# Norm statistics of layers 2 to 4 on ScalarE instead of VectorE and GpSimd

**Profiler page.** How to read it: one execution, slowest core, us unless ns; L and a number is a source line. 1 busy time by engine, 2 the same in 40 slices (tenths; PEclk the granted TensorE clock), 3 DMA queues, 4 the chain that set the end, 5 groups by cost and what they waited for, 6 DMA issues and landing times.

```text
span 296.7 us, 8273 instructions
## 1 busy us (share of the span) xinstructions
PE 286.2 (96%) x3230; PEld 230.3 (78%) x3230; DVE 207.7 (70%) x436; ACT 153.4 (52%) x279; POOL 102.3 (34%) x193
## 2 busy tenths in 40 slices
PE   8889989999999999999899999999999999999995
PEld 6778857776887767868677766788778889898994
DVE  4948979889989488587777846784687655554631
ACT  3421543746445865753857676657636553624120
POOL 7433021377208715916912404352431301110000
PEclk9999999999999999999999999999999999999999
DMA  4567630159401500510613526334550013001321
GB/s 119 178 174 226 218 103 16 39 136 275 110 3 53 162 2 4 169 46 6 174 40 90 158 65 178 122 106 113 146 146 4 3 35 108 2 0 38 106 73 71
DMA packets 32302, 28.33 MB, mean 95 GB/s; under 512 B 4280, under 2 KB 30816, under 8 KB 32264
## 3 DMA queue, kind: packets, MB, share of 16 engines
q1 hardware_dynamic: 31176, 27.31, 31.5%
q10 hardware_dynamic: 1088, 0.49, 0.6%
HBM read 8.68 MB, written 2.12 MB: 36 GB/s over the span
## 4 chain that ended last, share of the span: by engine, by line
PE 76%; POOL 7%; DVE 6%; DMA 4%; issue 3%; ACT 2%; ACTq 1%; SPq 1%; POOLq 0%; DVEq 0%
PE m_ps L1316 12%; PE o_ps L1257 9%; PE o_ps L1419 8%; PE m_ps L1323 5%; PE t_ps L1385 5%; PE m_ps L1441 5%; PE s_ps L1344 5%; PE m_ps L1453 4%; PE s_ps L1353 3%; POOL swapped L855 3%; PE t_ps L1390 3%; DVE neg_max L1130 3%; PE m_ps L1479 2%; PE m_ps L1470 2%; POOL turned L859 2%
## 5 line engine op out<-in xcount | busy, mean ns | idle before, releaser
L978 ACT ACTIVATE prob<-t_ps,lift 128x512 f32<-128x512 f32 x128 | 83.5, 685 | 55.4 <-DVE t_ps L1138 25.8
L1130 DVE TENSOR_REDUCE neg_max<-s_ps 128x2 f32<-128x512 f32 x96 | 62.0, 680 | 10.0 <-PE s_ps L1344 9.4
L1257 PE MATMUL o_ps<-idle_bf 128*128 128x104 bf16 x792 | 60.9, 209 | 0.0
L1257 PEld LDWEIGHTS o_ps<-idle_bf 128*128 128x128 bf16 x792 | 49.1, 98 | 7.4 <-issue 2.1
L1316 PE MATMUL m_ps<-xn,w_sb 128*128 128x256 f32 x192 | 45.7, 383 | 0.0
L1316 PEld LDWEIGHTS m_ps<-xn,w_sb 128*128 128x128 f32 x192 | 34.9, 190 | 4.6 <-DVE res L1161 0.2
L1419 PE MATMUL o_ps<-prob,v_sb 128*32 128x256 f32 (+2 forms) x768 | 35.6, 312 | 1.0 <-ACT prob L978 1.0
L1385 PE MATMUL t_ps<-q_st,k_st 98*128 98x256 bf16 x192 | 35.1, 274 | 1.3 <-DMA q_st<-max_t 1.2
L1344 PE MATMUL s_ps<-k_st,q_st 96*128 96x256 bf16 x192 | 35.6, 273 | 0.6 <-DMA k_st<-low 0.4
L1419 PEld LDWEIGHTS o_ps<-prob,v_sb 128*32 128x32 f32 x768 | 18.3, 109 | 11.3 <-issue 6.4
L833 POOL TENSOR_TENSOR low<-rest,mid 128x512 bf16<-128x512 f32 x16 | 18.5, 1160 | 17.7 <-ACT mid L865 17.7
(11 more groups left out here) (116 smaller groups left out, 446.5 us busy)
## 6 DMA issues: line engine op xcount, KB each, us to landing
q_st<-high SPq DMA_DIRECT2D x24, 128.0 KB
k_st<-high SPq DMA_DIRECT2D x24, 128.0 KB, 2.4
w_sb<-in_w SPq DMA_DIRECT2D x3, 768.0 KB, 4.9
q_st<-mid SPq DMA_DIRECT2D x16, 128.0 KB
k_st<-mid SPq DMA_DIRECT2D x16, 128.0 KB, 2.4
bias_kq<-bias_dram SPq DMA_DIRECT2D x1, 1536.0 KB, 9.0
x_in<-in_x SPq DMA_DIRECT2D x4, 256.0 KB, 3.5
q_st<-low SPq DMA_DIRECT2D x8, 128.0 KB
```

The lines of the kernel that those rows point to most:

```text
L978: nc.scalar.activation(prob[(n - 1) % NPROB][:], t_ps[(n - 1) % 2][:, :], ACT.Exp, scale=SCALE, bias=lift[:]).then_inc(exp_done, 1)
L1130: v.tensor_reduce(out=neg_max[turn_of(u) % 2][:, :, j if la == 0 else head(j)], in_=s_ps[(n - 1) % 2][:, :].rearrange("p (q k) -> p q k", ...
L1257: mm(o_ps[pair % 2][:, 512 - FILL_COLS:512], idle_bf[:], idle_bf[:, 0:FILL_COLS], start=False, stop=True, skip_group_check=True)
```

**Timings so far.**

| quantity | value |
|---|---|
| median time | 297.84 us (297.7 to 301.53, 3 runs) |
| profiled execution: time / span | 298.6 us / 296.7 us |
| TensorE matmul busy | 286.2 us (96%), 3230 instructions, 792 of them fillers |
| VectorE busy | 207.7 us (70%) |
| ScalarE busy | 153.4 us (52%) |
| GpSimd busy | 102.3 us (34%) |
| granted TensorE clock | 1.0 in every slice |
| chain that ended last | PE 76%, POOL 7%, DVE 6%, DMA 4%, issue 3%, ACT 2% |

**Computes.**

```python
def _gn(v, G=32, eps=1e-05):
    B_, H_, W_, C_ = v.shape
    g = v.reshape(B_, H_, W_, G, C_ // G)
    m = jnp.mean(g, axis=(1, 2, 4), keepdims=True)
    s = jnp.var(g, axis=(1, 2, 4), keepdims=True)
    return ((g - m) / jnp.sqrt(s + eps)).reshape(v.shape)
...
x = x + _L0_conv_ref(_gn(x), ...)   # 8 heads, relative position bias
x = x + _L1_conv_ref(_gn(x), ...)   # 16 heads, rotary positions
x = x + _L2_conv_ref(_gn(x), ...)   # 16 heads, chunks of 64 tokens and the chunk before
x = x + _L3_conv_ref(_gn(x), ...)   # attention along rows and along columns
```

**Change tried.** For each gn_stats item of layers 2 to 4 (twelve items) ScalarE makes the mean as the sum under Copy scaled by 1/256, and the mean square as the sum under Square scaled by 1/16, for each of the two channel halves. The full results of these four calls go to a bf16 tile that nothing reads. VectorE's bn_stats and bn_aggr, and GpSimd's two steps that turned a variance into a mean square, are gone. The tables of positions, offsets and fillers (TIMES, BIAS_ROWS, LOAD_AT, LAGS, FILLS) hold new values throughout; positions are in arbitrary units. The fillers in FILLS add up to 792 before and 805 after, 42 further ones at the start being in both.

Of the tables, the offsets of gn_stats, gn_mean, gn_rstd and gn_apply:

```diff
-    "vector": {... "gn_apply": -160.961, "gn_mean": -4.974, "gn_stats": -50.023, ...},
+    "vector": {... "gn_apply": -7.571, "gn_mean": 20.682, "gn_stats": 407.353, ...},
-    "scalar": {... "gn_apply": -41.393, "gn_stats": -392.547, ...},
+    "scalar": {... "gn_apply": 164.035, "gn_stats": 88.483, ...},
-    "gpsimd": {"gn_rstd": -25.868, "gn_stats": 144.46, ...},
+    "gpsimd": {"gn_rstd": 40.706, ...},
```

The rest of the diff, whole:

```diff
@@ -476,7 +480,7 @@
         x_sq = [sb(f"x_sq{i}", [P, TT, C]) for i in range(2)]
         group_sums = [sb(f"group_sums{i}", [P, TT, 2, NGROUP]) for i in range(2)]
         xn = [sb(f"xn{i}", [P, CT, TOK]) for i in range(2)]
-        stat6 = sb("stat6", [P, CT, 6])
+        summed = sb("summed", [P, 2 * CT, TOK], BF16)
         mean_var = sb("mean_var", [P, CT, 2])
         group_stats = [sb(f"group_stat{b}", [P, 2, NGROUP]) for b in range(NB)]
         mean_sq = sb("mean_sq", [P, NGROUP])
@@ -813,10 +817,6 @@
                         pool.wait_ge(big_done, TT)
                         pool.memset(k_ones(2), TWO_ONES).then_inc(k_ones_done, 1)
                         pool.wait_ge(k_ones_done, 2)
-                if kind == "gn_stats" and la > 0:
-                    pool.wait_ge(aggregated, n_stats1[item])
-                    pool_then_own(pool.tensor_tensor(mean_sq1[:], mean_var[:, :, 0], mean_var[:, :, 0], ALU.mult))
-                    pool.tensor_tensor(mean_var[:, :, 1], mean_var[:, :, 1], mean_sq1[:], ALU.add).then_inc(stats_done, 1)
                 if kind == "split1" and la == 1:
                     g = item[2]
                     pool.wait_ge(high_done, n_split1[item])
@@ -886,6 +886,18 @@
                     if b >= 2:
                         act.wait_ge(sums_done, 2 * (b - 1))
                     nc.scalar.activation(x_sq[b % 2][:], x_in[b][:], ACT.Square).then_inc(squared, 1)
+                if kind == "gn_stats" and la > 0:
+                    act.wait_ge(*((res0_done, b + 1) if la == 1 else (res_done, n_out1[("out", unit(la - 1, b))])))
+                    if n_stats1[item] > 1:
+                        earlier = [i for i in ORDER if i[0] == "gn_stats" and layer_of(i[1]) > 0][n_stats1[item] - 2][1]
+                        act.wait_ge(misc_ready, misc_filled(("gn_mean", earlier)))
+                        act.wait_ge(stats_done, n_stats1[item] - 1)
+                    for ct in range(CT):
+                        nc.scalar.activation(summed[:, 2 * ct], res[b][:, ct, :], ACT.Copy, scale=1.0 / TOK,
+                                             accum_out=mean_var[:, ct, 0:1])
+                        ins = nc.scalar.activation(summed[:, 2 * ct + 1], res[b][:, ct, :], ACT.Square, scale=1.0 / TOK ** 0.5,
+                                                   accum_out=mean_var[:, ct, 1:2])
+                    ins.then_inc(stats_done, 1)
                 if kind == "gn_apply" and la > 0:
                     act.wait_ge(shift_done, n_apply1[item])
                     if n_apply[item] > 2:
@@ -1034,17 +1046,6 @@
                     dve.wait_ge(squared, b + 1)
                     v.tensor_reduce(out=sums[:, :, 1, :], in_=x_sq[b % 2][:].rearrange("p t (g c) -> p t g c", c=GROUP),
                                     axis=AX.X, op=ALU.add).then_inc(sums_done, 1)
-                if kind == "gn_stats" and la > 0:
-                    dve.wait_ge(*((res0_done, b + 1) if la == 1 else (res_done, n_out1[("out", unit(la - 1, b))])))
-                    if n_stats1[item] > 1:
-                        before = [i for i in ORDER if i[0] == "gn_stats" and layer_of(i[1]) > 0][n_stats1[item] - 2][1]
-                        dve.wait_ge(misc_ready, misc_filled(("gn_mean", before)))
-                    for ct in range(CT):
-                        ins = v.bn_stats(stat6[:, ct, :], res[b][:, ct, :])
-                    then_own(ins)
-                    for ct in range(CT):
-                        ins = v.bn_aggr(mean_var[:, ct, :], stat6[:, ct, :])
-                    ins.then_inc(aggregated, 1)
                 if kind == "gn_mean":
                     n = NGROUP if la == 0 else CT
                     dve.wait_ge(misc_ready, misc_filled(item))
```

More of the change, by code:

```diff
@@ L226 @@
 TIMES = {
[L227 to L238, removed]
@@ L239 @@
-    "proj": {0: [218.36, 309.19, 309.2], 1: [681.29, 709.47, 752.92], 2: [1691.37, 1894.87, 2028.53],
[11 rows of a table removed]
-    "scores": {0: [1091.66, 1214.95, 1215.76, 1228.63, 1405.89, 1462.44, 1535.88, 1536.2],
[15 rows of a table removed]
-    "max_parts": {0: [1261.72, 1654.27], 1: [2323.39, 3011.62], 2: [3612.58, 4457.93], 3: [4947.28, 5992.8],
-        4: [6608.19, 8020.03], 5: [9495.05, 11145.99], 6: [11989.56, 13584.29], 7: [14681.2, 15841.34],
-        8: [16760.48, 17406.53], 9: [18373.75, 19174.79], 10: [21079.92, 21937.72], 11: [22841.7, 23439.19]},
@@ L270 @@
[L270 to L273, removed]
[15 rows of a table removed]
-    "values": {0: [2276.56, 2537.75], 1: [3832.24, 4308.19], 2: [5258.3, 5876.34], 3: [7293.19, 7504.91],
[4 rows of a table removed]
@@ L294 @@
[L294 to L299, removed]
@@ L300 @@
-    "out": {0: [2885.25], 1: [4814.76], 2: [6616.45], 3: [8433.01], 4: [11360.24], 5: [13258.24], 6: [15806.36],
-        7: [18223.41], 8: [20148.12], 9: [21705.24], 10: [23310.48], 11: [25226.64]},
-    "v_middle": {8: [15862], 9: [17500.05], 10: [20873.8], 11: [22283.56]},
-    "v_store": {12: [23865.79], 13: [24043.25], 14: [26750.46], 15: [26805.2]},
-    "v_columns": {12: [23880.27], 13: [25481.22], 14: [26802.72], 15: [26852.73]},
-    "axial_scores": {12: [23623.94], 13: [24079.7], 14: [25336.46], 15: [26630.38]},
@@ L306 @@
-    "axial_turn": {12: [24160.97], 13: [25347.94], 14: [26653], 15: [26963.57]},
-    "axial_rows": {12: [24334.57], 13: [25496.89], 14: [27017.04], 15: [27442.2]},
-    "axial_cols": {12: [24690.76], 13: [25817.17], 14: [27126.08], 15: [27459.66]},
-    "axial_out": {12: [26675.9], 13: [26697.1], 14: [27656.15], 15: [27774.89]},
-}
-BIAS_ROWS = (-473.09, -325.52)
-LOAD_AT = (1187.75, 1873.38, 1914.79, 2201.86, 4485.87, 2962.54, 7155.96, 17333.98)
+    "gn_stats": {0: [-325.44], 1: [494.01], 2: [928.51], 3: [1112.42], 4: [7108.97], 5: [10814.53], 6: [14490.06],
+        7: [17142.52], 8: [22408.23], 9: [25041.19], 10: [30114.42], 11: [33139.34], 12: [36675.13], 13: [38430.85],
+        14: [40769.79], 15: [44339.7]},
@@ new lines @@
+    "gn_mean": {0: [426.01], 1: [1112.41], 2: [2661.06], 3: [3478.49], 4: [7611.93], 5: [11646.84], 6: [15495.83],
+        7: [20471.27], 8: [24134.17], 9: [28985.55], 10: [31540.3], 11: [34386.02], 12: [37195.44], 13: [39329.45],
+        14: [42458.83], 15: [44343.74]},
+    "gn_rstd": {0: [478.82], 1: [1550.6], 2: [2732.67], 3: [3806.15], 4: [7876.71], 5: [11760.13], 6: [15535.88],
+        7: [20643.48], 8: [24350.23], 9: [29423.54], 10: [31750.82], 11: [34547.88], 12: [37499.15], 13: [39532.94],
+        14: [43461.3], 15: [44498.11]},
@@ new lines @@
+    "gn_apply": {0: [1025.95], 1: [1930.79], 2: [3582.04], 3: [4441.03], 4: [8140.92], 5: [12098.42], 6: [16229.19],
+        7: [21951.92], 8: [24793.77], 9: [29770.1], 10: [32495.03], 11: [35358.63], 12: [39033.95], 13: [40860.2],
+        14: [43862.55], 15: [44530.25]},
+    "proj": {0: [1206.49, 1615.71, 1682.8], 1: [2020.83, 2956.59, 3118.23], 2: [4303.57, 4491.18, 4524.28],
[11 rows of a table added]
+    "scores": {0: [3053.48, 3097.46, 3119.71, 3129.75, 3963.58, 3978.49, 3978.62, 3978.63],
[15 rows of a table added]
+    "max_parts": {0: [3880.54, 4124.6], 1: [5941.89, 6400.13], 2: [7161.19, 8526.97], 3: [10973.73, 11936.41],
+        4: [12754.98, 15157.21], 5: [16932.95, 19679], 6: [23181.58, 24757.25], 7: [27306.11, 29680.45],
+        8: [30922.93, 32008.38], 9: [33955.85, 34840.51], 10: [36887.89, 38040.85], 11: [39483.45, 41027.3]},
@@ new lines @@
+    "maxrows": {0: [3903.66, 4401.33], 1: [5973.63, 6845.06], 2: [8312.68, 8913.28], 3: [11418.27, 12086.05],
+        4: [13553.8, 15770.77], 5: [17775.5, 20604.9], 6: [23321.73, 25237.08], 7: [28189.97, 30194.81],
+        8: [31757.86, 32241.24], 9: [34061.11, 35207.34], 10: [37745.07, 38084.18], 11: [40093.58, 41279.67]},
+    "exp": {0: [4195.95, 4296.04, 4497.19, 4497.32, 5035.02, 5200.71, 5396.18, 5722.82],
[15 rows of a table added]
+    "values": {0: [5177.07, 6028.32], 1: [7946.81, 8906.05], 2: [10797.44, 11790.22], 3: [14093.94, 14577.28],
[4 rows of a table added]
@@ new lines @@
+    "normalise": {0: [6241.53], 1: [9140.54], 2: [12021.48], 3: [15296.45], 4: [17173.75, 19862.71],
+        5: [22991.73, 23350.1], 6: [28077.8, 29053.11], 7: [31808.69, 32332.42], 8: [35478.48, 35713.19],
+        9: [37534.54, 37931.65], 10: [39537.46, 39923.42], 11: [44029.75, 44033.26]},
+    "turn_back": {0: [6319.54], 1: [9477.2], 2: [12163.83], 3: [16085.25], 4: [19322.53, 20428.66],
+        5: [23393.36, 23997.69], 6: [28275.93, 29276.08], 7: [31958, 32584.39], 8: [35809.63, 36188.71],
+        9: [37991.95, 38005.72], 10: [39848.11, 40504.82], 11: [44090.52, 44174.23]},
@@ new lines @@
```

(97 more changed lines are left out.)

**After the run.** Change in run time: +1.8%.

The changed kernel takes 303.3 us (303.18 to 304.18, 4 runs); the kernel before took 299.68 us (297.7 to 302.48, 4 runs). The ratio is 1.0178, 95% interval 1.0137 to 1.022: slower, though the interval leaves open whether by more than 2%. The kernel before falls into two groups in all its runs here, 297 to 299.5 us and 301.5 to 303.6 us, so its medians move between 297.9 and 299.7 us from one set of runs to the next, the ratio sets the upper group aside and isn't that of the two medians, and differences of 1 us against it are not read.

What follows compares the result with a forecast made beforehand. TensorE, executing in order with fillers standing for about 43 us of waiting on other engines, was taken to bound the kernel. 297.8 - 3 (VectorE) + 1 (chain) + 0.7 (fillers) = 296.5 us, range 290 to 302 us.

Steps and rivals of the forecast that it cites:

- the new tables were charged 0.7 us: In TensorE's queue, the new filler table holds 805 fillers, 13 more, at 54 ns each: 0.7 us added.
- The gain of 3 us from VectorE: Between 60 and 120 us, some 6 us leave VectorE where it sets TensorE's waits; half, 3 us, counted as gained.
- The load on ScalarE, 28 us or more, perhaps 35: On ScalarE, four calls of 256 columns per item add at least 28 us, perhaps 35 us with reading out sums.
- The charge of 1 us for the calls' effect in the chain: In each item's own chain, 2.4 us or more of calls replace 1.16 us plus GpSimd steps and hand-overs: 1 us charged.
- The rival, exps delayed by ScalarE, 305 us: ScalarE's 28 to 35 us delay exps before TensorE's value products; a quarter shows, 305 us; slower by over 2%: chance 0.15.

Runs made afterwards that it cites:

- the short version: Changed kernel, tables and order untouched, with ScalarE's four calls of 256 tokens and sum read-outs cut to two calls on the first token: 302.21 us, ratio 1.0146.
- the move alone: Kernel before with its old tables, statistics of layers 2 to 4 on ScalarE where VectorE had them: 312.07 us, ratio 1.0436.

**Why the prediction was wrong.**

The forecast was 296.5 us with a range of 290 to 302 us, a small gain; the kernel took 303.3 us, a loss of 1.8%.

**The step that failed: the new tables were charged 0.7 us.** The forecast took the 13 additional fillers at 54 ns each as the whole price of the new order, and so took the order itself as good as the old one. The order is the main cause of the outcome. With the statistics cut to one token, so that they cost next to nothing on either engine, the new order still took 302.21 us and the old one 297.67 us: 4.5 us between the tables. (The two small calls that are left stand in ScalarE's queue in the new order and in VectorE's in the old one; in the stretch where the loss lies they wait for nothing.) Most of the loss lies at one place, the passage from layer 3 to layer 4. There the new order runs two projections ahead of the last value products of an image, and then has nothing but small products and fillers while VectorE and GpSimd turn and normalise their result; the old order keeps a projection for that gap. Over the same 20 us of useful matmuls 5.5 us go to fillers and gaps instead of 2.0 us. It isn't that there are too many fillers: with 109 of them taken out the kernel took 302.75 us in the one run with the clock at its full level (306.52 us in the median), and TensorE waited instead, 1.74 us at one output projection alone. A count of fillers says how long someone expected to wait, and the place of a filler says what work is missing there.

**The gain of 3 us from VectorE.** The forecast removed 12 us from VectorE and counted a part of them, since VectorE was the busiest helper between 60 and 120 us. The removal is as sized (busy time 207.7 to 197.3 us), but it set free next to nothing. Taking nearly all statistics off VectorE and GpSimd in the old order gave 297.67 us, with four of five runs at 297.33 to 298.26 us; eight runs of the kernel before beside it took 297.16 to 298.46 us. (The ratio given for this run, 0.9885 with an interval of 0.980 to 0.997, leaves room for more, but these times don't bear it out.) And in the old order with ScalarE's calls present the kernel took 312.75 us with VectorE's statistics still there and 312.07 us without, 0.7 us, which is inside the scatter. VectorE's 49.9 of 60 us said that it was loaded, not that TensorE waited for these calls.

**The load on ScalarE, 28 us or more, perhaps 35.** That is what the forecast put on ScalarE for four new calls per item and their read-outs. It was over-sized. A call of 256 columns took 405 ns and its read-out 188 ns, partly overlapped, and ScalarE's busy time grew by 17.2 us. The forecast had taken the price of the normalising call, 593 ns, which has two operands that hold one value per partition. The Trainium skill, "ScalarE: Activation LUTs", section "What ACT_TABLE_LOAD costs", gives 186 ns and 0.833 ns per column for a call with immediate scale and bias, and about 93 ns more for each such operand. By that the estimate is 399 ns for a call here and 585 ns for the normalising one; the trace agrees with 405 and 593 ns.

**The charge of 1 us for the calls' effect in the chain.** The forecast charged 1 us because each item's own chain gets no shorter. Cutting the calls short in the new order gave back 1.1 us (303.3 to 302.21 us). That fits the size, but the short version's runs spread over 300.94 to 303.5 us, so it isn't shown.

**The rival, exps delayed by ScalarE, 305 us.** The forecast named as the way to a loss that ScalarE's calls delay work that TensorE waits for. That mechanism is real, but it isn't where the changed kernel lost most of its time, and the delay that a trace shows, of the move alone in the old order, was of a normalising call before a projection and not of an exp. In the old order it costs some 13 us: the move alone took 312.07 us, and the same calls added to the kernel before, with sums that nothing reads, 312.75 us. Without their wait for the residual the kernel took 305.01 us (two runs at 303 us, two at 307 us). The new tables avoid most of that (303.3 us with the same calls) and pay for it with the order at the passage between the layers. Whether a search could find an order that avoids both wasn't tried.

**What to carry to other kernels.**

When a change comes with a new order of the work, price the order by itself: cut the changed operation to almost nothing in both orders and compare, before arguing about the operation. In an in-order queue a call costs its own time and also the time that it stands for its input with ready work behind it; with this kernel's old order the first was about 4.5 us and the second about 9.8 us, part of it through TensorE's lower clock after its waits. Fillers that cover a wait say where to look for work to put there, and taking them away doesn't shorten the wait.

**What the hardware showed that was not expected.**

Taking 109 fillers out of one stretch of 29 us cost more than it gave, by the clock. The changed kernel without them took 302.75 us in the run whose granted clock was 1.0, and 305.87 to 306.94 us in the four runs in which its mean was 0.983 to 0.989. In the profile of the kernel that also had its statistics cut, the windows view shows one such fall:

```profile
230.00:240.00 10.00, 8.26 (x107) 6.56 (x107) 4.64 (x9) 3.63 (x11) 0.81 (x2) 0.83 0.01 2
```

The granted clock is 0.83 on average over these 10 us, between the levels of 1.2 and 2.4 GHz, after stretches in which TensorE was busy 9.18 and 9.20 of 10 us with gaps in them; with the fillers it was busy 9.9 us or more of each and kept 1.0. Gaps alone don't decide it: in the run of the changed kernel at full clock TensorE was busy 8.60, 8.79 and 8.27 of the same three times 10 us, and the clock held. The Trainium skill, "TensorE: Matmul & The Clock Gate", Part 1, says that the clock depends on how busy the engine has been recently. The row with 0.83 fits that, but the run that was no busier and kept its clock shows that these busy times don't tell the two cases apart.

At the start the clock made 4 us of difference with the same order. After 40 fillers the same four matmuls took 1.89 us in the profile of the kernel before, and 3.58 us in the profile at 302.29 us of the old order with its statistics cut (first and second row):

```profile
4.73 1.89 PE L1276 MATMUL m_ps<-turned,rel_sb 32*8 32x512 f32 x4
4.73 3.58 PE L1269 MATMUL m_ps<-turned,rel_sb 32*8 32x512 f32 x4
```

In the second TensorE stays at half speed, the level of 1.2 GHz, until about 16 us, though the column of the granted clock says 1.00 there, and the same later projection starts at 21.22 us instead of 17.04 us. The new order has 14 more fillers behind the 40, and in its five profiles these matmuls start between 5.86 and 6.82 us and take 1.88 us.

A sum on ScalarE isn't free with the call: its read-out is an instruction of its own, 188 ns by the record, though four calls and four read-outs in a row took 1.7 us and not the 2.4 us that their durations add up to.
